# Padded image pairs, folded projections two quarters ahead, joined key and value transfers, and weight loads on GpSimd's queue, in an fp32 vision-transformer block

**Profile.** One profiled execution on the slowest core, in us unless ns is written; L12 is line 12 of the kernel. 1 busy time (PEld: TensorE's weight loads), 2 busy tenths in 40 slices (PEclk: granted clock), 3 DMA queues, 4 the chain that ended last, 5 costly groups with the idle time before them and its releaser, 6 DMA issues.

```text
span 339.9 us, 7257 instructions
## 1 busy us (share of the span) xinstructions
PE 261.3 (77%) x2094; PEld 211.5 (62%) x2095; DVE 170.2 (50%) x645; ACT 132.7 (39%) x205; POOL 150.2 (44%) x171
## 2 busy tenths in 40 slices
PE   0389888997985994988975598879999999998000
PEld 0134347755764773776542498779999999998000
DVE  0403424095858677199481544325555555554065
ACT  1003507428434750721111245435655555553002
POOL 8100000000037707734777778726666566666320
PEclk9999999999999999896989799979999999999655
DMA  6999628149477812100007314522343333332543
GB/s 191 307 322 353 250 65 348 29 113 265 150 244 244 314 29 81 48 7 27 29 10 124 91 45 64 83 34 42 50 54 53 50 50 50 52 50 28 125 138 123
DMA packets 37031, 40.24 MB, mean 118 GB/s; under 512 B 11189, under 2 KB 31187, under 8 KB 36625
## 3 DMA queue, kind: packets, MB, share of 16 engines
q1 hardware_dynamic: 27040, 34.48, 33.1%
q0 software_dynamic: 8384, 5.10, 11.3%
q10 hardware_dynamic: 1584, 0.39, 0.6%
HBM read 27.99 MB, written 12.40 MB: 119 GB/s over the span
## 4 chain that ended last, share of the span: by engine, by line
PE 44%; SPq 17%; DMA 13%; DVE 11%; ACT 8%; issue 5%; ACTq 2%; DVEq 0%; POOL 0%; POOLq 0%
PE bank L1267 19%; PE bank L1274 8%; SPq L331 6%; DMA wall<-in_xrim 5%; SPq L336 5%; DMA vblkT<-vT 4%; PE bank L1047 3%; PE bank L1127 3%; ACT vblk L570 2%; PE bank L1068 2%; DMA wall<-sums_odd 2%; PE bank L1134 2%; ACT rows L531 1%; PE bank L1085 1%; PE bank L1257 1%
## 5 line engine op out<-in xcount | busy, mean ns | idle before, releaser
L444 POOL DMA_INDIRECT lists<-rows,idx x64 | 63.0, 984 | 124.8 <-DVE idx L863 106.2
L1267 PE MATMUL bank<-kblk 128*128 128x128 f32 x640 | 82.3, 285 | 6.9 <-ACT kblk L637 4.2
L1267 PEld LDWEIGHTS bank<-kblk 128*128 128x128 f32 x640 | 78.3, 200 | 8.2 <-issue 8.2
L637 ACT ACTIVATE kblk<-wall 128x1024 f32 x40 | 42.2, 1057 | 21.5 <-issue 18.5
L627 ACT ACTIVATE vblkT<-bank 128x512 f32<-128x512 f32 x40 | 23.9, 597 | 52.8 <-PE bank L1267 52.8
L1047 PE MATMUL bank<-wall,wconv 128*128 128x512 f32 (+1 forms) x64 | 32.1, 648 | 14.9 <-DVE wconv L688 13.7
L1274 PE MATMUL bank<-wall,vblkT 128*128 x320 | 42.7, 277 | 0.7 <-DVE vblkT L937 0.7
L1274 PEld LDWEIGHTS bank<-wall,vblkT 128*128 128x128 f32 x320 | 39.1, 193 | 1.1 <-issue 0.9
L479 POOL DMA_INDIRECT sums_even<-kblk,ids x20 | 31.2, 1562 | 10.1 <-POOL waited L478 4.2
L479 POOL DMA_INDIRECT sums_odd<-kblk,ids x20 | 31.2, 1560 | 9.8 <-issue 8.6
L933 DVE COPY kblk<-bank 128x128 f32<-128x128 f32 x40 | 11.7, 292 | 44.2 <-PE bank L1257 44.2
(11 more groups left out here) (189 smaller groups left out, 328.1 us busy)
## 6 DMA issues: line engine op xcount, KB each, us to landing
wall<-in_wexp SPq DMA_DIRECT2D x16, 768.0 KB
wall<-in_xmain SPq DMA_DIRECT2D x3, 1536.0 KB, 10.0
kblk<-lists SPq DMA_DIRECT2D x40, 64.0 KB
wall<-in_taps SPq DMA_DIRECT2D x2, 960.0 KB, 8.6
wall<-in_xmain SPq DMA_DIRECT2D x2, 768.0 KB, 12.3
wall<-in_xrim SPq DMA_DIRECT2D x4, 384.0 KB, 12.9
sums_odd<-filler SPq DMA_DIRECT2D x1, 1088.0 KB, 5.5
kblk<-kT SPq DMA_DIRECT2D x32, 32.0 KB
```

What stands on the lines that cost most here:

```text
L444: pool.indirect_dma_start(out=lists, out_offset=bass.IndirectOffsetOnAxis(ap=idx[:, q, n:n + 1].bitcast(U32), axis=0), in_=rows[:, q * TPQ ...
L637: ac.activation(wcur[:, s, :], wall[:, bass.ds(e * WEXP, 2 * HID)], ACT.Copy).then_inc(wc_ok, 1)
L1267: last = T.matmul(bank[2 * s + c8 // HC][:, c8 % HC * P:(c8 % HC + 1) * P], wcur[:, s, c8 * P:(c8 + 1) * P], xT[:, s, :], start=True, stop ...
```

**Timings so far.**

| | us |
|---|---|
| time, median of 3 runs | 344.2 (343.95 to 346.41) |
| profiled execution, its own time | 341.75 |
| its span in the trace | 339.9 |

**Computes.**

```python
y = conv(concat([x, *shift4(x)]), conv_w) + conv_b          # 16 tokens per image
h = layernorm(y, 1e-3) * gamma + beta
h = h @ dense_w + dense_b
q, k, v = split(h @ w_qkv.T)                                # 8 heads of 16
h = layernorm(h + softmax(q @ k.T * 16**-0.5) @ v @ w_o.T)
tw = routing_weights(h)          # softmax over 4 groups and over 4 experts of each; up to 2 kept of each
for e in range(16):
    out += tw[:, e:e + 1] * (silu(h @ W1[e]) * (h @ W3[e])) @ W2[e]
return layernorm(h + out)
```

**Patch.**

- Scores and context are computed for pairs of images. Queries and probabilities are spread over two zero-padded tiles (even and odd images), so that a matmul has 32 rows for a pair, and two matmuls add into one result of [128, 512] instead of two banks of it.
- The convolution is made with the tokens as rows (the patches are the weights of TensorE), its bias through a row of ones. The copy to SBUF and the transposes that turned it are gone.
- Gamma, the dense layer and the query, key and value projections are multiplied together once at the start; projections are made from the normed tokens directly, and the separate dense product is gone. Norm, keys and values of quarter q + 2 are made during quarter q, and the value transposes of quarter q + 1 at the end of quarter q.
- Keys and values lie in one tile and are moved by 8 transfers per quarter, one per head.
- Expert weights are issued from GpSimd's queue: eight once the second quarter's patches are in, eight after the last convolution, ahead of the scatters in program order.
- On VectorE the scale chains of the two norms are joined, probabilities are normalized after the context, and the routing has fewer operations. The last quarter's routing is ordered behind the other work anew, with fewer filler matmuls (`keep_clock`).

```diff
-        QB = bank[0]
-        CONV = [bank[0], bank[2], bank[0], bank[0]]
-        TOKM, ATT = bank[1], bank[1]
-        VT, CTX = bank[2:4], bank[2:4]
-        SC, KB, VB = bank[4:6], bank[4], bank[5]
-        PT, X1T, CNT = bank[6], bank[6], bank[6]
-        NORM, H0T, LG, CTXT = bank[7], bank[7], bank[7], bank[7]
-
+        CONV = [bank[0], bank[1], bank[0], bank[0]]
+        ATT = bank[1]
+        VT = bank[2:4]
+        SC = bank[4]
+        KB = [bank[4], bank[5], bank[4], bank[4]]
+        PT, CTX, CTXT, CNT = bank[5], bank[5], bank[5], bank[5]
+        NORM, VB = bank[6], bank[6]
+        X1T, LG, QB = bank[7], bank[7], bank[7]
...
-            for dst, src in ((dw, dense_w), (wqkv, wqkv_t), (wo, wo_t)):
-                sp.dma_start(dst[:, :], src).then_inc(dma_c, 16)
             load_x(1, 1)
 
-            def load_experts(first, last):
-                for e in range(first, last):
-                    sp.dma_start(wall[:, e * WEXP:(e + 1) * WEXP], wexp[e]).then_inc(w_in, 16)
-
-            load_experts(0, 2)
             for q in range(2, NQ):
                 sp.wait_ge(conv_ok, q - 1)
                 load_x(q, q % 2)
...
             def blocks(q):
 
-                sp.wait_ge(zeros, 2)
+                sp.wait_ge(zeros, 1)
                 sp.wait_ge(k_ok, q + 1)
-                sp.wait_ge(sc_ps, q)
+                sp.wait_ge(v_ok, q + 1)
+                if q:
+                    sp.wait_ge(sc_ps, q)
+                    sp.wait_ge(vt_ps, 8 * q)
                 for h in range(HEADS):
-                    sp.dma_start(kblk[DK * h:DK * (h + 1), h, :],
-                                 kT[DK * h:DK * (h + 1), :]).then_inc(kblk_in, 16)
-                sp.wait_ge(v_ok, q + 1)
-                sp.wait_ge(vt_ps, 8 * q)
-                for h in range(HEADS):
-                    sp.dma_start(vblkT[DK * h:DK * (h + 1), h, :],
-                                 vT[DK * h:DK * (h + 1), :]).then_inc(vblk_in, 16)
+                    sp.dma_start(kvblk[DK * h:DK * (h + 1), IMG * h:IMG * (h + 1), :, :],
+                                 kvT[DK * h:DK * (h + 1), :, :, :]).then_inc(kv_in, 16)
...
             blocks(0)
-            load_experts(2, 6)
             blocks(1)
 
...
-            load_experts(6, 8)
-
-            sp.wait_ge(conv_ok, NQ)
-            load_experts(8, 11)
+            blocks(2)
             keep_rows(0)
-            blocks(2)
-            load_experts(11, E)
+            blocks(3)
             keep_rows(1)
-            blocks(3)
             keep_rows(2)
+
...
+            pool.memset(kvflat[:, :], 0.0).then_inc(zeros, 1)
+            for a in range(2):
+                pool.memset(qpair[a][:, :, 1 - a, :], 0.0).then_inc(zeros, 1)
+                pool.memset(ppair[a][:, :, 1 - a, :], 0.0).then_inc(zeros, 1)
+
+            def load_experts(first, last):
+                for e in range(first, last):
+                    pool.dma_start(wall[:, e * WEXP:(e + 1) * WEXP], wexp[e]).then_inc(w_in, 16)
+
+            pool.wait_ge(x_in[1], 32)
+            load_experts(0, E // 2)
+            pool.wait_ge(conv_ok, NQ)
+            load_experts(E // 2, E)
...
+            def fold_weights():
+                ac.wait_ge(small_in, 96)
+                ac.activation(dwg[:, :], dw[:, :], ACT.Copy, scale=gam[:, 0:1]).then_inc(fold_ok, 1)
+                ac.wait_ge(fold_ps, 1)
+                ac.activation(dwgT, bank[7][:, 0:D], ACT.Copy).then_inc(fold_ok, 1)
+                ac.wait_ge(fold_ps, 2)
+                ac.activation(wf[:, 0:D], bank[6][:, 0:D], ACT.Copy, scale=SCALE)
+                ac.activation(wf[:, D:3 * D], bank[6][:, D:3 * D], ACT.Copy)
+                ac.activation(dbrow[:, :], bank[5][:, 0:D], ACT.Copy)
+                ac.activation(bf[:, 3:4], bank[4][:, 0:1], ACT.Identity, bias=dbcol[:, 0:1]).then_inc(fold_ok, 1)
+                ac.wait_ge(fold_ps, 3)
+                ac.activation(bf[:, 0:1], bank[4][:, 1:2], ACT.Copy, scale=SCALE)
+                ac.activation(bf[:, 1:3], bank[4][:, 2:4], ACT.Copy).then_inc(fold_ok, 1)
 
...
                 if q:
-                    ac.wait_ge(kblk_in, 128 * q)
-                ac.activation(kT[:, :], KB[:, :], ACT.Copy).then_inc(k_ok, 1)
+                    ac.wait_ge(kv_in, 128 * q)
+                ac.activation(kvT[:, :, 1, :], KB[q][:, :].rearrange("p (m i) -> p m i", i=IPQ), ACT.Identity, bias=bf[:, 1:2]).then_inc(k_ok, 1)
 
...
             def queries_out(q):
                 ac.wait_ge(q_ps, q + 1)
-                ac.activation(qT[:, 0:QT], QB[:, :], ACT.Copy, scale=SCALE).then_inc(q_ok, 1)
+                for a in range(2):
+                    last = ac.activation(qpair[a][:, :, a, :], of_parity(QB, a), ACT.Identity, bias=bf[:, 0:1])
+                last.then_inc(q_ok, 1)
...
             for q in range(NQ):
-                values(q, (0, 1))
-                if q:
-                    attention_normed(q - 1, range(TPQ))
-                else:
-                    values(q, (2, 3))
+                if q == 0:
+                    values(0, (0, 1))
                 ac.wait_ge(sh_ok, q + 1)
                 ac.activation(sc[:, :, :], sc[:, :, :], ACT.Exp).then_inc(exp_ok, 1)
+                if q == 0:
+                    values(0, range(2, 8))
+                probs_out(q)
+                if q + 1 < NQ:
+                    queries_out(q + 1)
...
+            def patch_stats(q):
+                dve.wait_ge(conv_ok, q + 1)
+                stats(lambda t: CONV[q][:, t * D:(t + 1) * D], st6b[:, TPQ:, :], mvb[:, TPQ:, :], TPQ)
+                step(nc.vector.tensor_scalar(veps[:, TPQ:2 * TPQ], mvb[:, TPQ:2 * TPQ, 1], TOK_EPS, None, ALU.add))
+
+            def attention_stats(q):
+                dve.wait_ge(att_ps, q + 1)
+                stats(lambda t: ATT[:, t * P:(t + 1) * P], st6b, mvb, TPQ)
+                step(nc.vector.tensor_scalar(veps[:, 0:TPQ], mvb[:, 0:TPQ, 1], LN_EPS, None, ALU.add))
+
+            def scales(a, b):
+
+                settled()
+                rsqrt(rstdb[:, a:b], veps[:, a:b], newton[:, a:b])
+                nc.vector.scalar_tensor_tensor(out=shift[:, a:b], in0=mvb[:, a:b, 0], scalar=-1.0, in1=rstdb[:, a:b],
+                                               op0=ALU.mult, op1=ALU.mult).then_inc(stat_ok, 1)
 
             def shift_scores(q):
...
+            def normalize_context(q):
+                dve.wait_ge(ctx_ps, q + 1)
+                settled()
+                nc.vector.tensor_tensor(ctxs[:, :, :], CTX[:, :].rearrange("p (a d) -> p a d", d=DK),
+                                        srec[:, :].unsqueeze(2).to_broadcast([P, TPQ * HEADS, DK]),
+                                        ALU.mult).then_inc(ctxn_ok, 1)
...
+            def router_ranks(q):
+                other = lsh[:, :, :].unsqueeze(2).to_broadcast([P, R, 4, 4])
+                own = lsh[:, :, :].unsqueeze(3).to_broadcast([P, R, 4, 4])
+                dve.wait_ge(lsh_ok, q + 1)
+                step(nc.vector.tensor_tensor(gt[:, :, :, :], other, own, ALU.is_gt))
+                settled()
+                for i in range(1, 4):
+                    step(nc.vector.tensor_tensor(
+                        gt[:, :, i, 0:i], lsh[:, :, 0:i], lsh[:, :, i:i + 1].to_broadcast([P, R, i]), ALU.is_ge))
+                settled()
+                step(nc.vector.tensor_reduce(rank[:, :, :], gt[:, :, :, :], AX.X, ALU.add))
...
-            patch_norm(0)
-            patch_norm(1)
+            patch_stats(0)
+            scales(TPQ, 2 * TPQ)
+            patch_stats(1)
+            dve.wait_ge(yn_ok, 1)
+            scales(TPQ, 2 * TPQ)
             for q in range(NQ):
+                if q:
+                    attention_stats(q - 1)
+                if q + 2 < NQ:
+                    dve.wait_ge(yn_ok, q + 2)
+                    patch_stats(q + 2)
                 shift_scores(q)
-                if q and q + 1 < NQ:
-                    patch_norm(q + 1)
+                if q:
+                    scales(0, 2 * TPQ if q + 2 < NQ else TPQ)
+                elif q + 2 < NQ:
+                    scales(TPQ, 2 * TPQ)
+                sum_probs(q)
+                normalize_context(q)
                 if q:
                     router_logits(q - 1)
-                normalize_probs(q)
-                if q:
+                    router_ranks(q - 1)
                     router_weights(q - 1)
                     list_places(q - 1)
-                if q == NQ - 1:
-                    early_tiles()
-                attention_norm(q)
+            attention_stats(NQ - 1)
...
                 for ch in chunks:
-                    k = P if ch < 6 else RIM
+                    k = P if ch < 6 else RIM + 1 if ch == 6 else RIM
                     if q == 0 and ch == 0:
                         pe.wait_ge(wconv_ok, 1)
                         pe.wait_ge(x_first, 16)
                     if q == 0 and ch == 3:
                         pe.wait_ge(wconv_ok, 2)
+                        pe.wait_ge(x_in[0], 32)
```

(220 more changed lines are left out.)

385 lines of the change are left out of this document (138 added, 247 removed).

**After the run.** The edit cost 2.1% of the run time.

The changed kernel is slower: 350.88 us (349.42 to 351.15, 4 runs) against 345.01 us (343.95 to 346.41, 4 runs) of the kernel before beside it. The ratio is 1.0207, with a 95% interval of 1.015 to 1.0264. The profiled execution took 349.42 us, with a span of 347.6 us. The profiled execution of the kernel before took 341.75 us, less than the runs beside it, so the two traces lie 7.7 us apart and the medians 5.9.

The account below looks back on a forecast made before the run. VectorE was to bound later quarters at 21 us, with GpSimd's queue just full: first index at 50 + 29 + 21 + 2 = 102, then 102 + 3 x 20.5 + 8.2 = 172 against 185.72. Forecast 344 - 16 = 328 us, range 311 to 343.

Parts of the forecast that it names:

- the transfer stage: Between keys' first issue and values' landing TensorE's critical work waits 11.8 us; made two quarters ahead, it should hide behind the quarter before.
- GpSimd's queue is nearly full: With quarters of 21 us, scatters of 20.5 us a quarter and zero additions of 8.2 us just fill GpSimd's queue.
- 69.7 were forecast: GpSimd from first scatter indices to the sum's end: 3 x 20.5 us of scatters plus 8.2 of zero additions.
- the first index at 102 us: First scatter indices come at about 50 + 29 + 21 + 2 = 102 us, the third at about 142 instead of 157.
- 50 for the first scores: Start of the first quarter: the first transfer gains nothing and lands as before, at 50.3 us.
- 29 for the first quarter: First quarter stays near 29 us, as TensorE has two sets of value transposes and a convolution of 7.15 us there.
- 23 for the second up to its index: Second quarter: VectorE's work at 16 us, 21 with its waits, instead of about 30, plus 2 to the index.
- The strongest way to the other side: Weights on GpSimd's queue last to 140 us and hold up its scatters, giving 368 us; slower by over 1%: 0.09.
- 6.3 MB of weights share the DMA with the patches ahead of the first transfer: Weights and patches share the DMA ahead of the first transfer, so that it gains nothing over landing at 50.3 us.
- the expected 16 us: Whole kernel: a gain of 14 to 18 us, taken as 344 - 16 = 328 us.
- its sum ends at 172 us: GpSimd's scatters: 102 + 3 x 20.5 + 8.2 = 172 us, against 185.72 before; expert loop and end unchanged.

**Why the prediction was wrong.**

The measured outcome in one sentence: the change put more work on TensorE ahead of the second quarter's scores, and slowed part of it by strided reads, so that the third quarter's scatter index (the list places of its rows) came at 168.6 us instead of 156.2, and GpSimd's 16 scatters behind it carried this to the experts, whose first product moved from 186.50 to 195.59. The first quarter's scatters began 26.3 us later than before (124.76 against 98.45), and the faster quarters behind them made up 13.8. With token order (keys and values made from tokens, and scores reading keys, that lie side by side), and nothing else altered, the ratio to the kernel before fell from 1.0207 to 0.9966: the strided reads are as large as the whole loss.

1. **Right: the transfer stage leaves the path, and GpSimd's queue is nearly full.** The forecast said that making keys and values two quarters ahead would hide their transfers, and that a quarter of scatters takes 20.5 us of GpSimd. After the change only the first transfer is waited for, 0.30 us, and GpSimd idles 2.75 and 1.27 us between quarters, each time for the next index, where it idled 9.07 us before the third quarter. From its first scatter to the last quarter's first, 73.2 us passed (124.76 to 197.97), where 69.7 were forecast.

2. **Wrong, the step that failed: the first index at 102 us.** It was the sum of 50 for the first scores, 29 for the first quarter and 23 for the second up to its index. Measured were 55.8, 36.8 and 31.1 us: 123.7. The forecast let the first scores follow a transfer that lands at 50.3 us as before, kept the first quarter "near 29", and let VectorE bound the second; each of the three terms was too small, by 5.8, 7.8 and 8.1 us. The first term missed because the keys and values of the second quarter now stand ahead of the first scores on TensorE and hold it until 55.5. With the weights put back on SyncE's queue the first scores waited for no transfer and still began at 55.75.

3. **Why the first quarter took 36.8 and not 29 us.** The kernel before had 22.7 us between its first two scores (46.83 to 69.52). The whole convolution (7.31) and the second set of value transposes (6.5) that the change puts there would alone, as an estimate, have made 36.5, less what the change takes out of this stretch; the forecast named both and gave no sum. The strided reads came on top. Scores took 4.80 us, as they read keys 256 bytes apart at 477 ns an instruction, where the equally shaped context took 273; keys and values took 1.88 and 1.91 us where token order takes 1.02 each. Two sets of value transposes took 6.0 and 6.5 us, with waits of 0.18 and 0.77 us for ScalarE's copies in them. TensorE was busy 33.8 of 36.6 us, so all this counted. With six of eight chunks of the last quarter's convolution left out, which stands in this quarter now and became 5.4 us shorter, the second scores came 4.7 us earlier and the ratio fell to 1.0019: here most of TensorE's time goes to the end.

   The Trainium skill ("SBUF — State Buffer", Door 1: The DMA port swizzle) says that SBUF has lines of 16 bytes, and that each access which crosses to a new line pays. The trace agrees for steps of 64 and 256 bytes: 1037 ns against 595 with token order, and 477 against 273, a factor of about 1.75 for both. No run here tried a step below 16 bytes.

4. **Why the second quarter took 31.1 us up to its index, not 23.** The forecast took VectorE for the limit, at 21 us with its waits. TensorE was: in the 32.1 us from 92.60 it was busy 27.9 us, VectorE 14.5. The scores and products there are strided too, and the counts that the index needs (made by TensorE) stand behind all eight groups of value transposes. With the counts between the groups the first scatter came at 120.13 instead of 124.76, but the ratio stayed at 1.02: the third quarter's scatters moved by only 1.1 us, and those are what the experts wait for. So these 4.6 us of the miss cost next to nothing.

5. **The strongest way to the other side was named wrongly.** The forecast's case for a slower kernel was that weights on GpSimd's queue hold up the scatters. They did not: eight loads took 4.16 us of GpSimd, from 92.94, and it then idled 27.66 us until the first index. The forecast also said that 6.3 MB of weights share the DMA with the patches ahead of the first transfer, and let that only cancel what the joined transfers save. The transfer landed 9.0 us after its last issue, at 55.8; in the kernel before it landed 2.8 us after its last issue, at 50.3. In the kernel as changed this is hidden: TensorE was busy until 55.5, and with the weights back on SyncE's queue the ratio was 1.0218. Once TensorE is faster it is not: with token order the first scores waited 3.86 us and ran at the lower clock, and with the weights moved back to SyncE's queue as well the ratio fell from 0.9966 to 0.9796.

   The Trainium skill ("DMA: Bandwidth & Descriptors", Queues, rings and completion order) says that each DMA engine takes turns between the queues that have work for it, a packet at a time. That fits the transfer's delay while the weights' queue is full; no run here separates it from the plain share of the bandwidth, nor from the time at which the weights are issued, which moved with the queue.

6. **Where the expected 16 us went.** Of the gap from 328 to 351 us, 8.3 us are the strided reads (2.41% of 345, by the intervals 1.7 to 3.1%) and 5.9 us the weights' queue behind them (1.70%, by the intervals 0.9 to 2.5%). That leaves a kernel 2.0% faster than before, 7.0 us at 345. The remaining 9 us, to the forecast gain of 16, were not taken apart. 2.3 us of them are the forecast's own: its sum ends at 172 us against 185.72, a gain of 13.7 and not 16. And in the trace of the kernel with token order and with the weights on SyncE's queue the second scores still come 33.3 us after the first (29 forecast), with the last quarter's convolution and two sets of transposes between them. The padded pairs, the folded projections and the shorter work of VectorE were not run alone, so what each gives is open.

**What to carry to other kernels.**

When a schedule moves work ahead, price the stretch that receives it, engine by engine and with the new access patterns: what the later stages gain (here 13.8 us) is lost if the stretch ahead of them grows by more (26.3 us), and a serial engine behind them (GpSimd at 20.5 us a quarter) can't catch up. Compare products of equal shape in one trace: 477 against 273 ns told the strided read before any experiment. A change of a queue that shows nothing may be hidden behind another limit; try it again when that limit is gone.

**What the runs showed of the hardware that was not expected.**

- A matmul that reads single fp32 elements 256 bytes apart took 477 ns against 273 with runs of 16; one that reads them 64 bytes apart 1037 against 595 in order.
- The strided product hardly felt the clock. TensorE's timeline of the changed kernel, keys (strided) and queries (in order), at a granted 0.50 in the first two lines and at 1.00 in the last two:

```profile
37.74 2.07 PE L1102 MATMUL bank<-yT,wf 128*128 128x512 f32 x2 [0.69 <-ACT yT L536]
41.35 1.89 PE L1110 MATMUL bank<-yT,wf 128*128 128x512 f32 x2
51.85 1.97 PE L1102 MATMUL bank<-yT,wf 128*128 128x512 f32 x2 [0.69 <-ACT yT L536]
66.57 1.02 PE L1110 MATMUL bank<-yT,wf 128*128 128x512 f32 x2
```

  At half the clock the strided keys took 2.07 us instead of 1.97, the queries 1.89 instead of 1.02.
- The step of the read shows in weight loads too. The value transposes load images with elements 256 bytes apart in a median of 255 ns, where the kernel before, with 128 bytes, took 194 (after, then before):

```profile
L1138 PEld LDWEIGHTS bank<-ident,kvblk x128: 220/255/267, 60.6 to 144.1; 128*128 128x128 f32 x128
```

```profile
L1127 PEld LDWEIGHTS bank<-ident,vblkT x128: 185/194/256, 50.4 to 143.8; 128*128 128x128 f32 x128
```

- With token order, TensorE did 0.01 us of work in the 3.8 us ahead of the first scores and was then granted 0.50 for all of them. They took 3.64 us instead of 1.95, so a wait of 3.86 us cost 5.55.
